# Wider strips for the fetched windows of a graph layer: 224 targets with 32 runs, where there were 112 with 17

## What was changed

Strips are 224 targets wide (8 in a pass instead of 16) and have room for 32 runs of 128 edges (instead of 17), which makes 256 chunks a pass instead of 272. A one-hot has 224 columns and there are 7 buffers for them in the space of the 12. One-hots are written 8 tiles ahead of their use instead of 10. As 32 runs x 4 strips fill 128 partitions, the lists of the strips are gathered in two fetches instead of four, and the second half of each list goes away.

```diff
-STRIP = 112
+STRIP = 224
...
-CHUNK = 17
+CHUNK = 32
+PARTS_OF = P // CHUNK
...
-    BEGIN, TAIL, LEAD, SETTLE, AFTER, APART = 28, 22, 10, 6, 8, 2
+    BEGIN, TAIL, LEAD, SETTLE, AFTER, APART = 28, 22, 8, 6, 8, 2
...
-                        for v in range(8):
+                        for v in range(PARTS_OF):
                             for n in range(2):
...
-                    pool.wait_ge(e_seg, 2)
-                    for h in range(2):
-                        for q in range(2):
-                            nc.gpsimd.indirect_dma_start(code_s[:, h * 2 + q, :], None, runs_d[:, :],
-                                                         bass.IndirectOffsetOnAxis(ap=run_row[:, h, q:q + 1], axis=0)).then_inc(e_listed, 16)
+                    pool.wait_ge(e_seg, 1)
+                    for q in range(2):
+                        nc.gpsimd.indirect_dma_start(code_s[:, q, :], None, runs_d[:, :],
+                                                     bass.IndirectOffsetOnAxis(ap=run_row[:, q:q + 1], axis=0)).then_inc(e_listed, 16)
...
-                        by_strip = to.rearrange("p (w c) -> p w c", c=CHUNK)
-                        turned_s = h_ps[0][:, :].rearrange("p (h w c) -> p h w c", h=2, c=CHUNK - 1)
-                        nc.vector.tensor_copy(by_strip[:, :, 0:CHUNK - 1], turned_s[:, 0, :, :])
-                        nc.vector.tensor_copy(by_strip[:, :, CHUNK - 1:CHUNK], turned_s[:, 1, :, 0:1]).then_inc(e_ltc, 1)
+                        nc.vector.tensor_copy(to, h_ps[0][:, 0:LISTED]).then_inc(e_ltc, 1)
...
-                        for b in range(4):
+                        for b in range(2):
                             m = nc.tensor.transpose(h_ps[0][:, b * P:(b + 1) * P], (row_s, key_s)[n][:, b, :], ident[:, :])
...
-        HOTS = 12
+        HOTS = 7
```

More of the change, by code:

```diff
@@ L322, in sums @@
             listed.at = PAIRS * REACH - RUNS
-            code_s = listed.take(4, P, dt=I32)
-            row_s, key_s = listed.take(4, P), listed.take(4, P)
+            code_s = listed.take(2, P, dt=I32)
+            row_s, key_s = listed.take(2, P), listed.take(2, P)
             near_rel = scratch.take(PAIRS * REACH // 2).bitcast(F16).rearrange("p (q e) -> p q e", q=PAIRS)[0:PG]
@@ L344, in sums @@
             seg_f = tmp("seg_f", [P, 2, 2])
-            run_add = tmp("run_add", [P, 2])
+            run_add = tmp("run_add", [P, 1])
             strip_base = tmp("strip_base", [P, 2])
-            run_row = tmp("run_row", [P, 2, 2], U32)
+            run_row = tmp("run_row", [P, 2], U32)
             over_full = tmp("over_full", [P, 2])
@@ L393, in sums @@
             DINV = 6
-            TABLES = 11
+            TABLES = 10
             def batch_done(j):
@@ L435, in strips_round @@
                         sp.wait_ge(e_segd, 16)
-                        per = P // 8
-                        for v in range(8):
+                        for v in range(PARTS_OF):
                             for n in range(2):
-                                first_group, pair = (v + n) % 8 * STRIP_GROUPS, (v + n) // 8
-                                sp.dma_start(seg_i[v * per:(v + 1) * per, n, :], bass.AP(strips_d.tensor, first_group * 2 * PAIRS + 2 * pair, [[0, per], [2, 2]]),
+                                first_group, pair = (v + n) % PARTS_OF * STRIP_GROUPS, (v + n) // PARTS_OF
+                                sp.dma_start(seg_i[v * CHUNK:(v + 1) * CHUNK, n, :], bass.AP(strips_d.tensor, first_group * 2 * PAIRS + 2 * pair, [[0, CHUNK], [2, 2]]),
                                              allow_slow_non_contiguous=True).then_inc(e_segb, 16)
@@ L519, in tables @@
                         dve.wait_ge(e_pool, 8)
-                        e.done(nc.vector.tensor_scalar(place_i[:, 1:2], place_i[:, 0:1], P // 8 - 1, None, ALU.bitwise_and))
-                        e.done(nc.vector.tensor_scalar(place_i[:, 2:3], place_i[:, 0:1], 4, None, ALU.logical_shift_right))
-                        e.done(nc.vector.memset(run_add[:, 1:2], float((CHUNK - 1) * P // STEP)))
+                        e.done(nc.vector.tensor_scalar(place_i[:, 1:2], place_i[:, 0:1], CHUNK - 1, None, ALU.bitwise_and))
+                        e.done(nc.vector.tensor_scalar(place_i[:, 2:3], place_i[:, 0:1], 5, None, ALU.logical_shift_right))
                         e.settle()
@@ L568, in strips_known @@
                     def strips_known():
-                        dve.wait_ge(e_segb, 16 * 16)
+                        dve.wait_ge(e_segb, 16 * 2 * PARTS_OF)
                         e.then(nc.vector.tensor_scalar(seg_i[:, 0, :], seg_i[:, 0, :], 4, None, ALU.logical_shift_right))
                         e.then(nc.vector.tensor_copy(seg_f[:, :, :], seg_i[:, :, :]))
-                        for h in range(2):
-                            nc.vector.tensor_scalar(run_row[:, h, :], seg_f[:, 0, :], run_add[:, h:h + 1], float(STARTS - 1), ALU.add, ALU.min).then_inc(e_seg, 1)
+                        nc.vector.tensor_scalar(run_row[:, :], seg_f[:, 0, :], run_add[:, 0:1], float(STARTS - 1), ALU.add, ALU.min).then_inc(e_seg, 1)
                         e.then(nc.vector.scalar_tensor_tensor(over_full[:, :], seg_f[:, 0, :], -float(STEP), seg_f[:, 1, :], ALU.mult, ALU.add))
@@ L578, in lists_split @@
                     def lists_split():
-                        dve.wait_ge(e_listed, 64)
+                        dve.wait_ge(e_listed, 32)
                         flat_s = code_s.rearrange("p b e -> p (b e)")
@@ L588, in lists_split @@
                         dve.wait_ge(e_split, 1)
-                        for h in range(2):
-                            for q in range(2):
-                                nc.vector.tensor_scalar(key_s[:, h * 2 + q, :], code_s[:, h * 2 + q, :], strip_base[:, q:q + 1], None, ALU.subtract).then_inc(e_split, 1)
+                        for q in range(2):
+                            nc.vector.tensor_scalar(key_s[:, q, :], code_s[:, q, :], strip_base[:, q:q + 1], None, ALU.subtract).then_inc(e_split, 1)
                     def list_kept(n, to):
                         dve.wait_ge(e_lt, n + 1)
-                        by_strip = to.rearrange("p (w c) -> p w c", c=CHUNK)
-                        turned_s = h_ps[0][:, :].rearrange("p (h w c) -> p h w c", h=2, c=CHUNK - 1)
-                        nc.vector.tensor_copy(by_strip[:, :, 0:CHUNK - 1], turned_s[:, 0, :, :])
-                        nc.vector.tensor_copy(by_strip[:, :, CHUNK - 1:CHUNK], turned_s[:, 1, :, 0:1]).then_inc(e_ltc, 1)
+                        nc.vector.tensor_copy(to, h_ps[0][:, 0:LISTED]).then_inc(e_ltc, 1)
                     def ordered():
@@ L910, in list_turned @@
                         else:
-                            pe.wait_ge(e_split, 5)
+                            pe.wait_ge(e_split, 3)
                             pe.wait_ge(e_ltc, 1)
-                        for b in range(4):
+                        for b in range(2):
                             m = nc.tensor.transpose(h_ps[0][:, b * P:(b + 1) * P], (row_s, key_s)[n][:, b, :], ident[:, :])
```

## The computation

```python
for t in range(num_layers):                       # 3
    h = einsum('nf,kfg->nkg', x, init_w) if t == 0 else einsum('nkf,kfg->nkg', out, w)
    msg = h[edge_src] * norm[:, None, None]
    h = jax.ops.segment_sum(msg, edge_dst, num_segments=n)
    out = jax.nn.relu(h + root + b[None])
return out.mean(axis=1)
```

## Where the time went without the edit

| | before |
|---|---|
| time, median of 3 | 3367.04 us (3357.5 to 3371.47) |
| profiled execution's own time | 3366.41 us |
| its span | 3364.5 us |
| mean granted TensorE clock | 0.965 |
| TensorE busy | 3145.8 us, 93% |
| VectorE busy | 1344.0 us, 40% |
| GpSimd busy | 832.1 us, 25% |
| ScalarE busy | 770.8 us, 23% |

### Its profile

The page is one execution under the profiler, slowest core; times in us unless marked ns, Lnnn a source line. Parts: engine busy times, 40 slices in busy tenths (PEclk is TensorE's granted clock), DMA queues, the critical chain, the costliest instruction groups (busy, mean ns, idle before and its releaser), DMA issues. The chain is left out here.

```text
span 3364.5 us, 51929 instructions
## 1 busy us (share of the span) xinstructions
PE 3145.8 (93%) x18657; PEld 1907.3 (57%) x18658; DVE 1344.0 (40%) x5159; ACT 770.8 (23%) x1620; POOL 832.1 (25%) x808
## 2 busy tenths in 40 slices
PE   7798999999999999999999999999999998729998
PEld 3465666665655655655666655555555556516775
DVE  7846777777752222312222212222221005424443
ACT  3354555555540000000000000000000003313333
POOL 2100000000003666626656500000000001464555
PEclk9897999999999999999999999999999999859999
DMA  7220655755748777766777769989999985336886
GB/s 185 75 73 26 216 193 168 243 210 166 238 180 313 239 235 245 250 212 203 245 235 237 225 226 291 293 288 294 289 292 322 305 277 172 101 126 173 205 200 138
DMA packets 244598, 723.87 MB, mean 215 GB/s; under 512 B 35343, under 2 KB 153347, under 8 KB 242354
## 3 DMA queue, kind: packets, MB, share of 16 engines
q1 hardware_dynamic: 181140, 609.25, 55.2%
q0 software_dynamic: 48256, 99.18, 11.0%
q10 hardware_dynamic: 15006, 12.82, 1.3%
HBM read 542.84 MB, written 189.35 MB: 218 GB/s over the span
## 5 line engine op out<-in xcount | busy, mean ns | idle before, releaser
L1832 PE MATMUL first_sum<-stage,split 128*128 128x448 f16 x4704 | 950.3, 354 | 3.6 <-DMA split<-fresh_d 2.3
L1832 PE MATMUL first_sum<-stage,other 128*128 128x448 f16 x3332 | 688.6, 354 | 2.4 <-issue 2.4
L1832 PEld LDWEIGHTS first_sum<-stage,split 128*128 128x128 f16 x4704 | 449.8, 98 | 376.9 <-issue 7.6
L1782 PE MATMUL first_sum<-stage,other 128*128 128x448 f16 x2744 | 646.3, 353 | 0.2 <-ACT stage L1324 0.2
L1309 POOL DMA_INDIRECT stage<-fresh_d,lane_two x272 | 261.0, 959 | 1095.4 <-DMA fresh_d<-split 932.8
L1832 PEld LDWEIGHTS first_sum<-stage,other 128*128 128x128 f16 x3332 | 315.0, 98 | 247.2 <-issue 4.1
L1324 ACT ACTIVATE stage<-group_ps 128x392 f16<-128x392 f32 x784 | 385.4, 497 | 292.2 <-PE group_ps L1771 288.9
L1468 DVE TENSOR_SCALAR place<-iota_col,rel 128x196 f16<-128x196 f16 x1568 | 349.7, 266 | 0.0
L1782 PEld LDWEIGHTS first_sum<-stage,other 128*128 128x128 f16 x2744 | 252.9, 98 | 138.7 <-issue 0.9
L1309 POOL DMA_INDIRECT stage<-later_d,lane_two x272 | 261.1, 960 | 222.4 <-PE group_ps L1874 100.4
L1465 DVE TENSOR_TENSOR lanes<-iota_two,lane_two 128x256 f16<-128x256 f16 x784 | 225.9, 288 | 78.4 <-PE group_ps L1771 66.2
(11 more groups left out here) (382 smaller groups left out, 2963.4 us busy)
## 6 DMA issues: line engine op xcount, KB each, us to landing
stage<-adj_d SPq DMA_DIRECT2D x434, 784.0 KB
adj_d<-stage SPq DMA_DIRECT2D x14, 5488.0 KB, 18.4
row_d<-slow_rows SPq DMA_DIRECT2D x12, 3340.5 KB, 30.6
other<-pack_d SPq DMA_DIRECT2D x38, 898.0 KB
split<-row_d SPq DMA_DIRECT2D x38, 393.0 KB
stage<-root_d SPq DMA_DIRECT2D x28, 448.0 KB
xnT_d<-other SPq DMA_DIRECT2D x14, 448.0 KB
split<-root_d SPq DMA_DIRECT2D x14, 448.0 KB, 4.0
```

What stands on the lines that cost most here:

```text
L1782: m = mm(acc[b][k][:, 0:WIN], other[:, h, half, k * P:(k + 1) * P], stage[b][:, h, :], start=(h == 0 and half == 0), stop=(h == TILES - 1 ...
L1832: m = mm(acc[b][k][:, 0:WIN], side(t)[:, h, part, k * P:(k + 1) * P], ring[:, i, r, :], start=(h == 0 and part == 0), stop=(h == TILES - 1 ...
```

## On the chip

Slower: a run takes 2.2% more time than it did.

| | before | after |
|---|---|---|
| median, 8 runs each | 3360.77 us (3355.42 to 3371.91) | 3438.54 us (3434.22 to 3441.28) |
| ratio | 1 | 1.0224, 95% interval 1.0208 to 1.024 |
| span of the profiled execution | 3364.5 us | 3439.9 us |
| TensorE busy | 3145.8 us | 3225.8 us |
| VectorE busy | 1344.0 us | 1354.5 us |

With five more runs the kernel before came out at 3360.8 us, not at the 3367.0 us that the prediction started from. The ratio is a growth of 75 us (70 to 81), and the two medians lie 78 us apart; the prediction had 88.

What follows compares the result with a forecast made beforehand. The prediction took TensorE to bound the first two passes: from 3367.0 us, 89 to 90 us more for wider chunk matmuls, perhaps 3 us less set-up and 1 to 2 us of new waits gave 3455 us, likely 3438 to 3472.

Steps and rivals of the forecast that it cites:

- TensorE is the limit of the two passes: First two passes: TensorE limits, VectorE and GpSimd idle 120.7 and 100.4 us until it has used a chunk.
- a narrow matmul is paid by its columns: Chunk matmuls on TensorE: 47.5 ns for 112 columns, 190 ns for 448, so about 95 ns for 224.
- the wider matmuls cost 89 to 90 us more: Chunk matmuls, both passes: 2176 x 47.5 ns = 103 us before, 2048 x 94 ns = 193 us after.
- The rival that each narrow matmul costs a fixed time: Chunk matmuls: double width free, 128 fewer save about 6 us, time about 3358 us; no separate chance given.
- 7 one-hot buffers and one-hots written 8 tiles ahead: One-hot supply in the passes: fewer, larger steps and a lead of some 7 us; 1 to 2 us allowed for waits.
- the set-up gets some 3 us shorter: Set-up: two gathers, eight small transfers and some short VectorE operations leave, for perhaps 3 us less.
- a few us of issue: TensorE's waits over both passes: 10.0 us once for a fetch and a few us of issue, otherwise without a break.

## Review

### Why the prediction had the right direction, and 12 us too many

The main cause of the loss is the columns that TensorE streams for the fetched windows. Wider strips don't mean fewer runs: an edge is in one strip whatever the width, so the number of runs of 128 edges nearly stays (256 a pass for 272), while every run is multiplied with a one-hot of twice the columns. Over the two passes these matmuls took 196.9 us of TensorE instead of 111.3, by the distances from start to start. That is 85.6 us more, while the span grew by 75.4 us: everything else together took some 10 us less. With the matmuls of the changed kernel cut back to 112 columns, and all else kept, it took 3351.2 us; the kernel before with only these matmuls widened took 3452.0 us.

Point by point:

- That TensorE is the limit of the two passes: it was. The passes grew by 38.7 and 38.8 us with the work added to TensorE alone. That VectorE waited for TensorE 338.9 us with the one-hots instead of 120.7 proves less, as fewer buffers and the shorter lead alone, in the kernel before, took this wait to 265.6 us at the same time of the kernel. GpSimd's wait for TensorE says more: 182.9 us with the fetches of the second table instead of 100.4, and 103.9 with the buffers and the lead alone. The prediction's view of the waits ended at 1990 us; the pass ends at 2004 us with one more wait, 6.8 us before and 8.1 after.
- That a narrow matmul is paid by its columns: it is, 49 ns for 112 columns, 96 ns for 224, 189 ns for 448. The weight load of each, 98 ns in the profile, is hidden even at a distance of 49 ns. The Trainium skill (TensorE: Matmul & The Clock Gate, section "Wait — 56ns, not 53.3ns?") gives columns / 2.4 GHz plus about 2.5 ns once the clock is up, which is 49, 96 and 189 ns; the trace agrees, at a granted clock of 1.00 (the 2.4 GHz level). The same page of the Trainium skill, in "Back-to-back issue gap", has about 81 ns for 128 columns in a stream of loads and matmuls; the 49 ns for 112 columns here do not bear that out, and the measurement decides.
- That the wider matmuls cost 89 to 90 us more: by the middle distances it is 90.0 us. The sum was right for a stream without gaps, with some luck: it took 47.5 ns and 94 ns a matmul, where 49 and 96 were measured, and its own reading for the wide one was 95.
- The rival that each narrow matmul costs a fixed time, so that double width is free: it falls. Issuing each matmul of 224 columns as two of 112 added 2048 matmuls and 7.3 us to them, 3.6 ns each (2 ns by the middle distances, the rest small gaps).
- That 7 one-hot buffers and one-hots written 8 tiles ahead, for 12 and 10, make 1 to 2 us of new waits: the buffers and the lead alone, in the kernel before, gave 3360.4 us, ratio 1.0 (0.999 to 1.001). No new wait came.
- That the set-up gets some 3 us shorter: the first pass began 2.5 us earlier in the profiled execution; but among the six profiled kernels it began anywhere from 1027.4 to 1032.8 us, so this term is within the scatter and not shown.

The step that failed is a silent one: that the rest of TensorE's time in the passes is the same before and after. The sum counted the added columns on top of a stream taken as gapless. The kernel before had small gaps with its narrow matmuls, and with the wide ones they are all but gone: 4.4 us less on the chunk matmuls (those of the fetched windows), 4.9 us less on the dense matmuls and 3.3 us less on the products of the rows, 12.6 us of the 90. That is the distance to the forecast, by the profiles: 90.0 - 12.6 us in the two passes, 2.5 less ahead of them and 0.4 more behind them make 75.3 us, where the forecast added up 88. The prediction had looked at TensorE's waits and set "a few us of issue" aside as too small to matter, and it had no look at the distances inside the stream, where another 3.3 us lay that no wait shows. The kernel before with wide chunk matmuls and no other change confirms it (3452.0 us): 102 us by columns (2168 matmuls x 47 ns), 97.6 us on the chunk matmuls, 87 us in the passes. The reverse gives only part of it back: in the changed kernel with its matmuls cut to 112 columns the rows' products took 2.3 us more than in the changed kernel, but the dense matmuls only 0.8 us more, and the chunk matmuls had 0.8 us of gaps where the kernel before had 4.7. So wide matmuls take the gaps away, while narrow ones alone don't make most of them.

What the gaps are is settled in part. The 60 ns in front of a row's fp32 product come from the width of the matmul just before: behind 112 columns the first fp32 record takes 172 ns (65 of 66 rows in the kernel before, all 66 with 7 buffers, all 50 in both versions of the changed kernel with narrow matmuls), behind 224 columns 125 ns (all 50, and all 66 in the kernel before with wide ones), behind 448 columns 109 ns. The fp32 weight load lasts 192 ns in the profile, against 98 for fp16, so that a short predecessor hides less of it is likely, but was only argued. The longer waits on issue (6.8 us and 3.6 us in two profiles with narrow matmuls and a time that is the same, 2.0 and 1.8 us in the changed kernel with narrow ones, 0.2 and 0.3 us with wide ones) go with narrow matmuls, one profile each. They don't go with the number of matmuls in a stretch: with the split ones TensorE ran 3414 matmuls from 1060 to 1450 us with no idle time, at a DMA share of 0.66, where the kernel before ran 2861 and idled 3.2 us at 0.73. Nor does the transfer load alone make them: the changed kernel with narrow matmuls had the same share, and nearly the same number of matmuls, and idled 0.3 us. The two stretches (from:to, length, then busy us and instructions of TensorE, of its weight loads, of VectorE, ScalarE and GpSimd; granted clock, DMA share, GB/s), the kernel before first:

```profile
1060.00:1450.00 390.00, 386.83 (x2861) 234.42 (x2859) 109.78 (x392) 19.30 (x41) 245.65 (x257) 1.00 0.73 240
1060.00:1450.00 390.00, 389.70 (x2842) 235.99 (x2840) 116.70 (x361) 19.78 (x43) 237.61 (x246) 1.00 0.73 241
```

What makes these gaps stays open.

### What to carry to other kernels

A product with a one-hot costs TensorE the width of the one-hot for each run of edges. So where TensorE is the limit, widening the strips to save runs or fetches doesn't pay unless the matmul costs more than its columns. Measure the distance between starts, at two widths that are in the trace already, before such a change. When the added work goes into a stream, look also for the small gaps of the stream as it is, inside groups and not only in the waits: here some 12.6 of 90 us went with the wider matmuls.

### What the runs showed of the hardware

- Matmuls of 112 columns with a full 128x128 fp16 weight load before each ran every 49 ns, though one load lasts 98 ns in the profile. Splitting a matmul of 224 columns in two cost 3.6 ns on average.
- The first fp32 matmul record of a row (112 ns from start to start otherwise) took 172 ns behind a matmul of 112 columns, 125 behind one of 224 and 109 behind one of 448.
- A VectorE comparison of 224 fp16 columns took 277 ns on average where one of 112 took 266, but the middle one took 277 against 246 and the shortest 155 against 129. Doubling the width cost some 30 ns here, far less than double.
- The 7 buffers and the lead of 8 tiles changed VectorE's wait for TensorE from 120.7 to 265.6 us and the kernel's time not at all (3360.4 us against 3361.3): a helper's wait can grow without any loss.
